# Deeper list products, weight gathers by halves, four result buffers and a reordered end in an attention and expert kernel on eight cores

## The diff under test

`SECOND` names the second-layer tiles that follow each first-layer tile; the last few are moved ahead. The last tile's turn is done on TensorE instead of by DMA. The one-hot pairs get four buffers, and their products are taken two positions after they are built instead of one. ew1 and ew3 of an expert are separate tensors, gathered apart, each after the matmuls that read its half. `yb` has four buffers, and the scatter is issued ahead of the gathers of its step. Four instead of three experts' first matrices are cast early; fc2 and fc3 of the shared expert are loaded later; the first x rows wait for parts of wq, and the small gate matrix is loaded later.

```diff
-LAG = 3
+SECOND = {n: [n - 3] for n in range(3, NTILE)}
+SECOND[NTILE - 4] = [NTILE - 7, NTILE - 6]
+SECOND[NTILE - 3] = [NTILE - 5]
+SECOND[NTILE - 2] = [NTILE - 4, NTILE - 3]
+SECOND[NTILE - 1] = [NTILE - 2, NTILE - 1]
...
                 for i in range(4):
+                    if i > 0:
+                        y.wait_ge(s_wq[min(i + 1, 3)], 16)
                     y.dma_start(out=xr[i][:], in_=x_in[i*128:(i+1)*128, :]
...
-                g.dma_start(out=gw_v[:, :, 0:8],
...
-                    if c < 3:
+                    if c < 4:
                         copy13(c)
...
-                    if n == 3:
+                    if n == 8:
                         g.dma_start(out=fc[1][:], in_=wsrc(fc_in[1])).then_inc(s_fc[1], 16)
-                    if n == 14:
+                    if n == 28:
                         g.dma_start(out=fc[2][:], in_=wsrc(fc_in[2])).then_inc(s_fc[2], 16)
...
-                def load13(n):
+                def load_half(n, m):
                     k, i = ORDER[n], tile_of(n)
                     g.indirect_dma_start(
-                        out=w13[k][:], out_offset=None, in_=t13_hbm,
+                        out=w13_v[k][:, m, :, :].rearrange("p c f -> p (c f)"),
+                        out_offset=None, in_=t13_hbm[m],
...
                 for n in range(NTILE):
-                    if later(n) is not None:
-                        g.wait_ge(t_r3, n + 1)
-                        load13(later(n))
-                    if n >= LAG and later(n - LAG) is not None:
-                        g.wait_ge(t_ry, n - LAG + 1)
-                        load2(later(n - LAG))
+                    for m in SECOND.get(n - 1, ()):
+                        y_scatter(m)
                     for m in range(5 if n == 0 else n + 7, n + 8):
                         if m < NTILE:
                             g_rows(m)
-                    if n > LAG:
-                        y_scatter(n - LAG - 1)
-                for n in range(NTILE - LAG - 1, NTILE):
-                    y_scatter(n)
+                    if later(n) is not None:
+                        g.wait_ge(t_r1, n + 1)
+                        load_half(later(n), 0)
+                        g.wait_ge(t_r3, n + 1)
+                        load_half(later(n), 1)
+                    for m in SECOND.get(n, ()):
+                        if later(m) is not None:
+                            g.wait_ge(t_ry, m + 1)
+                            load2(later(m))
+                for m in SECOND[NTILE - 1]:
+                    y_scatter(m)
...
+                def last_turn():
+                    n = NTILE - 1
+                    t.wait_ge(s_hrow, n + 1)
+                    for c in range(NC_K):
+                        ins = t.transpose(TB[:, c*128:(c+1)*128],
+                                          hr_b[n % 3][:, c*128:(c+1)*128], ident[:])
+                    ins.then_inc(t_tu, 1)
...
-                    for c in range(2 * q - 2, 2 * q):
+                    for c in range(2 * q - 4, 2 * q - 2):
                         if 0 <= c < 2 * NT:
                             t.wait_ge(s_ab, c + 1)
-                            t.matmul(LT[:, 0:NV*TCOL], a_b[c % 2][:], b_b[c % 2][:],
+                            t.matmul(LT[:, 0:NV*TCOL], a_b[c % 4][:], b_b[c % 4][:],
...
                 for n in range(1, NTILE):
-                    if n == NTILE - 1:
-                        layer2(n - 3)
-                        layer2(n - 2)
                     layer1(n)
-                    if LAG <= n < NTILE - 1:
-                        layer2(n - LAG)
-                layer2(NTILE - 2)
-                layer2(NTILE - 1)
+                    for m in SECOND.get(n, ()):
+                        layer2(m)
...
-                        if c >= 2:
-                            v.wait_ge(t_ls, c - 1)
+                        if c >= 4:
+                            v.wait_ge(t_ls, c - 3)
...
-                    if n >= 3:
-                        s_.wait_ge(s_ys, 16 * (n - 2))
+                    if n >= 4:
+                        s_.wait_ge(s_ys, 16 * (n - 3))
```

More of the change, by code:

```diff
@@ L49, in build_program @@
     gbt_in = nc.dram_tensor("gbt", [128, NE], F32, kind="ExternalInput").ap()
-    ew13_in = nc.dram_tensor("ew13", [NE * 128, 2 * NC_K * DM], F32,
-                             kind="ExternalInput").ap()
+    ew13_in = [nc.dram_tensor(f"ew{m}", [NE * 128, NC_K * DM], F32,
+                              kind="ExternalInput").ap() for m in (1, 3)]
     ew2_in = nc.dram_tensor("ew2", [NE * 128, NC_K * DM], F32,
@@ L61, in build_program @@
     rows_hbm = nc.dram_tensor("ln2_rows", [S + 128, DM], BF16, kind="Internal").ap()
-    t13_hbm = nc.dram_tensor("ew13_bf", [NE * 128, 2 * NC_K * DM], BF16,
-                             kind="Internal").ap()
+    t13_hbm = [nc.dram_tensor(f"ew{m}_bf", [NE * 128, NC_K * DM], BF16,
+                              kind="Internal").ap() for m in (1, 3)]
     t2_hbm = nc.dram_tensor("ew2_bf", [NE * 128, NC_K * DM], BF16,
@@ L117, in build_program @@
         ys = overlay([(f"ys{i}", DM, F32) for i in range(4)])
-        gt2, gt3, gt4, gt5, ht3, hr2 = overlay([
+        gt2, gt3, gt4, gt5, ht3, hr2, yb3 = overlay([
             ("gt2", DM, BF16), ("gt3", DM, BF16), ("gt4", DM, BF16), ("gt5", DM, BF16),
-            ("ht3", DM, BF16), ("hr2", DM, BF16)])
+            ("ht3", DM, BF16), ("hr2", DM, BF16), ("yb3", DM, F32)])
         es.enter_context(nc.sbuf_tensor("region_b", [128, NC_K * DM], BF16))
@@ L151, in build_program @@
             ("wf", 2 * NT, F32)])
-        _o, a0, a1, b0, b1 = overlay([
-            ("o_pad", 9 * 512 + 2048, BF16), ("a0", 128, BF16), ("a1", 128, BF16),
-            ("b0", NV * TCOL, BF16), ("b1", NV * TCOL, BF16)])
+        _o, *ab = overlay([("o_pad", 9 * 512 + 2048, BF16)]
+                          + [(f"a{i}", 128, BF16) for i in range(4)]
+                          + [(f"b{i}", NV * TCOL, BF16) for i in range(4)])
         ht0, ht1, ht2, _h2, sR, g0, g1, g2, gt0, gt1 = overlay([
@@ L164, in build_program @@
         g_b, gt_b = [g0, g1, g2], [gt0, gt1, gt2, gt3, gt4, gt5]
-        ht_b, a_b, b_b = [ht0, ht1, ht2, ht3], [a0, a1], [b0, b1]
-        hr_b, y_b = [hr0, hr1, hr2], [yb0, yb1, yb2]
+        ht_b, a_b, b_b = [ht0, ht1, ht2, ht3], ab[:4], ab[4:]
+        hr_b, y_b = [hr0, hr1, hr2], [yb0, yb1, yb2, yb3]
         w13 = [wA13, wB13, wC13]
@@ L210, in build_program @@
         hbank = lambda n: Pm[1 + n // 2][:, (n % 2) * 512:(n % 2 + 1) * 512]
-        s_ident, s_tri, s_cst = sem("s_ident"), sem("s_tri"), sem("s_cst")
-        s_gbt, s_gw, s_pay = sem("s_gbt"), sem("s_gw"), sem("s_pay")
+        s_ident, s_cst = sem("s_ident"), sem("s_cst")
+        s_gw, s_pay = sem("s_gw"), sem("s_pay")
         s_wq = [sem(f"s_wq{i}") for i in range(4)]
@@ L218, in build_program @@
         s_x = [sem(f"s_xrow{i}") for i in range(4)]
+        s_htv, t_tu = sem("s_htv"), sem("t_tu")
         s_zst, s_cv, s_ab, t_ls = sem("s_zst"), sem("s_cv"), sem("s_ab"), sem("t_ls")
         s_l2 = [sem(f"s_lrow{i}") for i in range(4)]
-        s_w13 = [sem(f"s_wone{i}") for i in range(3)]
+        s_wh = [[sem(f"s_w{m}of{i}") for i in range(3)] for m in ("one", "three")]
         s_w2 = [sem(f"s_wtwo{i}") for i in range(3)]
@@ L236, in build_program @@
         s_evt, s_silu, s_hb, s_ye = sem("s_evt"), sem("s_silu"), sem("s_hb"), sem("s_ye")
-        s_lg, s_th, s_oh, s_pos = sem("s_lg"), sem("s_th"), sem("s_oh"), sem("s_pos")
+        s_lg, s_th, s_oh = sem("s_lg"), sem("s_th"), sem("s_oh")
         s_tab, s_sel = sem("s_tab"), sem("s_sel")
@@ L241, in build_program @@
                                       sem("t_gk"))
-        t_f, t_r, t_tr, t_g, t_rank, t_cnt = (sem("t_f"), sem("t_r"), sem("t_tr"),
-                                              sem("t_g"), sem("t_rank"), sem("t_cnt"))
+        t_f, t_r, t_tr, t_g, t_rank = (sem("t_f"), sem("t_r"), sem("t_tr"),
+                                              sem("t_g"), sem("t_rank"))
         t_h1, t_h3, t_y = sem("t_h1"), sem("t_h3"), sem("t_y")
@@ L277, in _ @@
                 y.dma_start(out=ident[:], in_=ident_in).then_inc(s_ident, 16)
-                y.dma_start(out=tri[:], in_=tri_in).then_inc(s_tri, 16)
-                y.dma_start(out=gbt[:], in_=gbt_in).then_inc(s_gbt, 16)
+                y.dma_start(out=tri[:], in_=tri_in).then_inc(s_ident, 16)
+                y.dma_start(out=gbt[:], in_=gbt_in).then_inc(s_ident, 16)
                 for i in range(4, NT):
@@ L371, in _ @@
                         g_turn(n + 5)
-                    h_turn(n)
+                    if n < NTILE - 1:
+                        h_turn(n)
             @block.gpsimd
             def _(g):
-                g.dma_start(out=gw_v[:, :, 0:8],
-                            in_=gwt_in.rearrange("(c p) f -> p c f", p=128)
-                            ).then_inc(s_gw, 16)
                 for k in range(4):
@@ L415, in _ @@
                     xt_group(k)
+                g.dma_start(out=gw_v[:, :, 0:8],
```

(77 more changed lines are left out.)

## The program it belongs to

```python
x = x + attn(layernorm(x))
x = x + ffn(layernorm(x))

def attn(x):
    query, key_, value = x @ Wq, x @ Wk, x @ Wv
    gq = sum_s(query * softmax(query * SCALE))
    p = gq * key_
    gk = sum_s(p * softmax(p * SCALE))
    return query + (gk * value) @ Wr

def ffn(xt):
    w, idx = top_k(sigmoid(xt @ gate_w.T + gate_b), 2)      # of 6 experts
    ge = normalized weights, zero where not chosen
    y = sum_e ge[:, e] * ((silu(xt @ ew1[e].T) * (xt @ ew3[e].T)) @ ew2[e].T)
    z = (silu(xt @ fc1.T) * (xt @ fc2.T)) @ fc3.T
    return y + z
```

## The kernel as it stood

| what | value |
|---|---|
| median of the runs | 1722.58 us |
| profiled execution, its own time | 1712.05 us |
| its span, slowest core (core 3) | 1710.5 us |
| spans of the other seven cores | 1663.4 to 1685.2 us |
| PE busy | 1526.2 us (89%) |
| shares of the chain that ended last | PE 73%, DMA 17%, DVE 4% |
| start of the first product `P<-wq_sb,xT` | 38.94 us |
| three copies `ew_bf<-ew` issued early | 211 to 234 us; DMA engines quiet again at about 335 us |
| the other three, and the first of the second-layer matrices | 491 to 633 us |
| end of the last matmul on core 3 | 1684.25 us |

### Its profile

How to read it: one execution, slowest core, us unless ns; L and a number is a source line. 1 busy time by engine, 2 the same in 40 slices (tenths; PEclk the granted TensorE clock), 3 DMA queues, 4 the chain that set the end, 5 groups by cost and what they waited for, 6 DMA issues and landing times.

```text
span 1710.5 us, 21807 instructions; the slowest of 8 cores (1663.4 to 1710.5 us)
## 1 busy us (share of the span) xinstructions
PE 1526.2 (89%) x7443; PEld 686.6 (40%) x7443; DVE 549.0 (32%) x956; ACT 420.1 (25%) x569; POOL 479.3 (28%) x513
## 2 busy tenths in 40 slices
PE   2999999898899686999996999999993899999993
PEld 0444444344444232444442444444441334444441
DVE  1777777475545353432221111111110011111100
ACT  1786355044441000111110222221220112221221
POOL 3115455122110000010001344444440334444331
PEclk9999999899999786899998999999997899999997
DMA  9996999599759999986567677777999998688785
GB/s 188 214 225 138 195 114 113 71 264 288 248 89 114 125 146 156 171 163 225 201 218 210 122 127 128 125 130 132 257 264 86 143 175 140 124 130 126 110 215 79
DMA packets 220347, 277.51 MB, mean 162 GB/s; under 512 B 170768, under 2 KB 171024, under 8 KB 217296
## 3 DMA queue, kind: packets, MB, share of 16 engines
q0 software_dynamic: 49312, 159.22, 56.2%
q1 hardware_dynamic: 170928, 116.90, 29.7%
HBM read 618.13 MB, written 110.36 MB: 426 GB/s over the span
## 4 chain that ended last, share of the span: by engine, by line
PE 73%; DMA 17%; DVE 4%; issue 3%; POOL 1%; ACT 1%; DVEq 0%; SPq 0%; POOLq 0%; ACTq 0%
PE P L774 23%; PE P L790 11%; DMA out<-yb,tidx 11%; PE P L757 8%; PE P L732 6%; PE P L739 6%; PE P L647 6%; PE P L622 5%; PE P L688 4%; DMA ln_rows<-ln 2%; DMA wq_sb<-wq 2%; PE P L676 1%; DMA out<-xs 1%; DMA gt<-g 1%; DVE b L1065 1%
## 5 line engine op out<-in xcount | busy, mean ns | idle before, releaser
L1158 DVE TENSOR_TENSOR hr<-sR,P 128x1024 bf16<-128x1024 f32 x69 | 84.3, 1222 | 690.9 <-PE P L774 618.5
L1315 ACT ACTIVATE yb<-P,tw 128x1024 f32<-128x1024 f32 x69 | 76.9, 1114 | 460.8 <-PE P L790 345.0
L774 PE MATMUL P<-wA,gt 128*128 128x512 bf16 x736 | 165.4, 384 | 13.9 <-DMA gt<-g 13.9
L774 PE MATMUL P<-wC,gt 128*128 128x512 bf16 x736 | 165.6, 384 | 6.9 <-DMA wC<-ew_bf,widx 6.9
L774 PE MATMUL P<-wB,gt 128*128 128x512 bf16 x736 | 162.6, 379 | 0.0
L539 POOL DMA_INDIRECT out<-yb,tidx x69 | 111.6, 1617 | 148.7 <-DMA out<-yb,tidx 135.9
L757 PE MATMUL P<-fc,hb 128*128 128x512 bf16 x512 | 136.5, 430 | 0.0
L1294 ACT ACTIVATE silu<-P 128x512 f32<-128x512 f32 x64 | 38.2, 597 | 352.1 <-PE P L732 352.1
L622 PE MATMUL P<-wq_sb,xT 128*128 128x512 bf16 x512 | 119.2, 388 | 5.1 <-DVE w L886 2.8
L732 PE MATMUL P<-xT,fc 128*128 128x512 bf16 x512 | 122.6, 383 | 0.0
L739 PE MATMUL P<-xT,fc 128*128 128x512 bf16 x512 | 120.9, 379 | 0.0
(11 more groups left out here) (171 smaller groups left out, 1596.9 us busy)
## 6 DMA issues: line engine op xcount, KB each, us to landing
ew_bf<-ew POOLq DMA_DIRECT2D x6, 4096.0 KB, 75.6
out<-xs SPq DMA_DIRECT2D x40, 512.0 KB, 14.6
xr<-x SPq DMA_DIRECT2D x32, 512.0 KB, 9.1
xs<-x SPq DMA_DIRECT2D x32, 512.0 KB, 11.5
ew_bf<-ew POOLq DMA_DIRECT2D x6, 2048.0 KB, 26.8
ln_rows<-ln SPq DMA_DIRECT2D x32, 256.0 KB, 11.1
xT<-xt POOLq DMA_DIRECT2D x7, 1024.0 KB, 57.0
ys<-out SPq DMA_DIRECT2D x12, 512.0 KB, 11.4
```

Of the source, the lines that this page charges most:

```text
L774: ins = t.matmul(Pm[1 + m][:, h*512:(h+1)*512], gt_v[n % 6][:, c, :], w13_v[k][:, m, c, h*512:(h+1)*512], start=(c == 0), stop=(c == NC_K ...
L1158: v.tensor_tensor(out=hr_b[n % 3][:], in0=sR[:], in1=Pm[2][:], op=OP.mult).then_inc(s_hrow, 1)
L1315: s_.activation(out=y_b[n % 3][:], in_=Pm[0][:], func=AF.Copy, scale=tw[:, i:i+1]).then_inc(s_yev, 1)
```

## On the chip

New time over old: 0.945, so faster.

The changed kernel takes 1627.23 us (1622.84 to 1628.26) against 1722.73 us before; the ratio is 0.945, 95% interval 0.9406 to 0.9495. Every median here is over executions that lay within 1.5% of their kernel's fastest and in which no die was slower as a whole. The profiled execution took 1626.2 us, its slowest core (now core 4) 1624.7 us. The eight cores lie between 1598.0 and 1624.7 us, closer together than the 1663.4 to 1710.5 us of before.

The account below looks back on a forecast made before the run. TensorE was taken to set the end nearly everywhere. Gains of 50 us (list stage), 4 (start) and 16 (routed tiles and end) sum to 70; 1722.6 less 70 gives 1653 us, range 1625 to 1685.

Parts of the forecast that it names:

- waits and clock together: List stage: TensorE's waits for pairs and its low granted clock cost some 65 us beyond the matmuls at full rate.
- The term itself: List stage: products taken two positions after the pairs are built gain 50 us on every core.
- the 15 us left for VectorE: List stage: VectorE needs about 2.5 us a position, which the eight short ones do not quite hide; 15 us left for that.
- The start: Start of the kernel: x rows and gate matrix move behind wq, whose wait is 29.2 us; an estimated 4 us gained.
- The routed tiles and the end: Core 3, routed tiles and end: fewer waits for result buffers and earlier last scatters gain 16 us together.
- The reason: Core 3, routed tiles: 35.6 us lost to result buffers waiting for scatters, 25.9 in one piece behind a weight gather.
- it covers 10 us: Routed tiles: a fourth result buffer covers one tile more, about 10 us.
- the strongest counter-case: Transfers hold the list stage and the fourth early copy, about 41 us, falls into normalizing: about 1744 us; given little chance.

## Review

### Why the prediction was right, and where its terms were off

The main cause of the gain is the list stage: the stretch from first to last list product fell from 160.7 to 98.7 us on the typical core, 62 of the 63 us that its stages gained in sum. Each slab of the shared expert has eight short positions in a row, each with one product of eight matmuls (fc3, here y). Before, TensorE asked in each of the 16 short positions of two slabs for the pair that VectorE could begin only after the y product just finished, and stood still for about 2.4 us, 38.8 us in all, at a granted clock of 0.67 and 0.57 in the two blocks. With the deeper list products alone put into the kernel before, the stretch was 98.7 us on every core too. With four buffers but the products still taken one position after the pairs it was 159.7 us and the kernel took 1693.40 us: the position at which TensorE asks is what counts, the buffers only allow it.

The prediction said that the stage costs waits and clock together, some 65 us beyond its matmuls at full rate. That was right, and the clock part is shown: with the products still taken one position after the pairs and 128 extra matmuls, whose result nobody reads, put into the waits, the stretch fell from 159.7 to 140.6 us, the median core from 1674.8 to 1655.0 us and the kernel from 1693.40 to 1683.57 us. So some 19 of the 62 us were the clock, which had fallen towards the lower of its two levels, 1.2 of 2.4 GHz, because of the idle time and not of the transfers, whose share stayed at 0.96 to 0.98. The waits themselves fell by 33.0 us, from 38.8 to 5.8, which leaves up to 29 of the 62 us to the clock; between 19 and 29 the runs do not decide. The Trainium skill, "TensorE: Matmul & The Clock Gate", section "A second HAM failure mode: psum-queue depth-cycling", describes a clock that swings where TensorE idles briefly and often between groups of matmuls. The traces agree, with 0.67 and 0.57 in the two blocks before and 1.00 in the list stage after, though TensorE waits for VectorE here and not, as there, for PSUM.

The term itself was mis-sized: 50 us were counted, 62 measured. What was off is the 15 us left for VectorE, which was said not to keep up in the short positions. It does lag there, but by at most 0.6 us a time, 5.8 us in all. A short position took 2.5 us after the change, just what was worked out for VectorE, and TensorE's own matmuls fill all but some 0.4 us of it, so there was little to leave room for.

The start was given 4 us. The first query product came 13.8 us earlier, the wait for wq fell from 29.2 to 15.0 us; but the query products then took 6.8 us longer, so 7 us stayed.

The routed tiles and the end were given 16 us on the slowest core. On that core (core 3) the routed stage went from 738.1 to 715.3 us and the end from 26.6 to 19.6 us, less 3.9 us lost at the first tiles: 26 us. The reason was half right. The wait of 25.9 us for a result buffer is gone, but the next limit is the gather itself, which now holds TensorE for 15.9 us on the same core. At the third routed tile it waits 18.2 us for a weight gather, where it waited 13.9 us for that tile's rows before, and this is the loss at the first tiles. That the scatter leaves ahead of the gathers is worth some 12 us at the end: put behind them again, the stretch from the last matmul to the end was 30.3 us instead of 17.9 and the kernel took 1650.52 us. It is not what removed the waits for result buffers, which stayed at 2.8 to 4.2 us on every core with the scatter put back; the fourth buffer is the likely cause, but that it covers 10 us was not tried by itself. Nothing shows that starting the first half of a gather earlier carries the worst core's gain: with both halves late the worst routed stage was 714.6 us.

Two terms were missing, and the strongest counter-case held their mechanism. It feared that the transfers would hold the list stage and that the fourth early cast would fall, with about 41 us, into the normalizing stage. The cast does fall there, with 21.6 us: with three early casts in the changed kernel that stage took 136.2 us, with four 157.8. Since 136.2 us is 13 us less than before the change, 8.7 us are lost in all; what gave the 13 us is not shown. The later loads of the shared expert's matrices are the likely cause, but they were not undone by themselves. But the list stage is not held by transfers at all; they bite one stage later. With the deeper list products alone put into the kernel before, the stretch behind the lists grew from 162.5 to 189.4 us, since casts that used to finish inside the list stage now ran beside the output rows that are reloaded and added, and these came late: four casts were still to be issued behind the last list product, two in the changed kernel. With three early casts in the changed kernel the stretch was 194.9 us, and the kernel took 1649.03 us. So the early cast, which the prediction saw as a risk alone, saves 32.4 us behind the lists for the 21.6 us that it costs before them. The Trainium skill, "DMA: Bandwidth & Descriptors", section "Issuing engines are not separate DMA queues", says that transfers started by different engines share the same DMA engines and interleave. The trace agrees: with the deeper list products alone, row stores that SyncE issued while casts issued by GpSimd were running landed in 61.1 us, and those behind the casts in 13.5 us.

In sum the forecast of 1653 us was 26 us high: 12 from the list stage, 3 from the start, some 10 from the routed tiles and the end, less the 9 of the normalizing stage that it left out. These account for 16 of the 26 us. The other 10 are in the starting point: the profiled execution of the kernel before, whose stages are compared here, took 1712.05 us, 10.7 us less than the median of 1722.73; which core stalls longest differs from run to run and was not followed further. The measured 1627.23 us lies 2 us inside the lower end of the stated range, 1625 us, so the range held by little: without the 8.7 us lost in the normalizing stage, which the sum left out, it would not have held.

### What to carry to other kernels

When one engine asks for what another can only begin after the asking engine's own last result, more buffers don't help; move the request one step later. Price such gaps with the clock: here short stops, often, came close to halving the rate of the work between them (3.62 us instead of 1.89 for eight matmuls). And when a stage is shortened, look at which transfers used to finish inside it, and start them earlier in the same change.

### What the runs showed of the hardware

128 extra matmuls, whose result nobody reads, made the kernel 10 us shorter and its median core 20 us. Without them TensorE stood still for 1.84 and 0.69 us in each position of 6.5 us, and the granted clock was 0.76 in the first y block and 0.83 over the list stage. With them the longer stop was filled, 0.68 us of idle time were left in a position of 4.87 us, and the clock was 0.96 and 0.98.
